# The projection one graph later behind the scores, three query and key products ahead of the context, and the remainder of x made by GpSimd

### Which function is being tuned?

```python
q = heads(x @ Wq + bq); k = heads(x @ Wk + bk); v = heads(x @ Wv + bv)
scores = einsum('bhqd,bhkd->bhqk', q, k) / sqrt(64)
probs = softmax(scores + where(adj, 0, -9e15), axis=-1)
ctx = einsum('bhqk,bhkd->bhqd', probs, v)
h = x + ctx @ Wf + bf
out = (h - mean(h)) / sqrt(var(h) + 1e-5)
```

### What was edited?

TensorE makes the projection in the next slot, right behind the scores, and all three chunks of queries and keys ahead of the context. ScalarE's and VectorE's lists are set in a new order: the casts of v and the exponentials come first, the context's split last. The remainder of x goes from VectorE to GpSimd, first in its slot, with x_in loaded and x_bf made one slot later. The small addition of epsilon becomes a tensor_tensor with a column of constants.

```diff
 # TensorE
             def projection(s):
-                pe.wait_ge(ctx_lo_done, s.at(0))
-                if s.after(2):
-                    pe.wait_ge(resid_done, s.at(-1))
+                pe.wait_ge(ctx_lo_done, s.at(-1))
+                if s.after(3):
+                    pe.wait_ge(resid_done, s.at(-2))
...
             def slot(s):
                 if s.has(0):
                     scores(s)
+                if s.has(-2):
+                    projection(s)
                 if s.has(-1):
                     transposed_probs(s)
                 if s.qk():
-                    qk_products(s, 0)
-                    qk_products(s, 1)
+                    for i in range(CH):
+                        qk_products(s, i)
                 if s.has(-1):
                     context(s)
-                if s.qk():
-                    qk_products(s, 2)
                 if s.has(1):
                     values(s)
-                if s.has(-1):
-                    projection(s)
 # ScalarE
             def slot(s):
+                if s.has(0):
+                    act.wait_ge(v_done, s.at(1))
+                    nc.scalar.copy(v_hi[:, s.half(0), :], b_ps[:, 0:HID]).then_inc(v_hi_done, 1)
+                    for p in range(CH):
+                        exps(s, p)
                 if s.has(-1):
                     for part, cols in enumerate((slice(0, 512), slice(512, 768))):
                         act.wait_ge(pt_done[part], s.at(0))
                         nc.scalar.copy(pt_hi[:, cols], pc_ps[:, cols]).then_inc(pt_hi_done[part], 1)
-                if s.has(0):
-                    exps(s, 0)
                 if s.qk():
-                    qk_biased(s, 0)
-                    qk_biased(s, 1)
-                if s.has(0):
-                    exps(s, 1)
+                    for i in range(CH):
+                        qk_biased(s, i)
+                if s.has(4):
+                    act.wait_ge(xt_done, s.at(5))
...
+                    nc.scalar.copy(xt_hi[...], xt_full[:, s.half(0)]).then_inc(xt_hi_done, 1)
                 if s.has(-1):
                     act.wait_ge(ctx_done, s.at(0))
...                 # ctx_hi, two casts
-                # exps(s, 2); qk_biased(s, 2); xt_hi of graph n+4; v_hi of graph n+1
 # GpSimd
             def slot(s):
-                if s.has(2):
-                    jb = (s.j + 2) % RING
+                if s.has(3):
+                    pool.wait_ge(xt_hi_done, s.at(4))
+                    cols = slice(s.half(1) * TOK, (s.half(1) + 1) * TOK)
+                    nc.gpsimd.tensor_tensor(xt_lo[:, s.parity(3), :, cols], xt_full[:, s.half(1)],
+                                            xt_hi[:, s.parity(3), :, cols].bitcast(F32),
+                                            ALU.subtract).then_inc(xt_lo_done, 1)
+                if s.has(1):
+                    jb = (s.j + 1) % RING
...
```

More of the change, by code:

```diff
@@ L119, in build @@
         minus_half = sb("minus_half", [128, 1])
+        eps_col = sb("eps_col", [128, 1])
         x_in = sb("x_in", [TOK, RING, HID])
@@ L224, in slot @@
                     x_quads_load(s.at(5), jx)
[L225 to L228, removed]
                 if s.has(4):
+                    if s.after(0):
+                        long_met(sp, s, x_loaded[s.j], 16)
+                        sp.wait_ge(x_bf_done, s.at(1))
+                    sp.dma_start(x_in[:, s.j, :], x[s.at(4)]).then_inc(x_loaded[s.j], 16)
                     if s.after(0):
@@ L249, in _ @@
             nc.gpsimd.memset(minus_half[:], -0.5).then_inc(consts_made, 1)
-            pool.wait_ge(consts_made, 1)
+            nc.gpsimd.memset(eps_col[:], EPS).then_inc(consts_made, 1)
+            pool.wait_ge(consts_made, 2)
             pool.wait_ge(out_bias_made, 1)
             def slot(s):
-                if s.has(2):
-                    jb = (s.j + 2) % RING
-                    pool.wait_ge(x_loaded[jb], s.turn(2, RING))
-                    if s.after(2):
-                        pool.wait_ge(resid_done, s.at(-1))
+                if s.has(3):
[6 more added lines that the diff above has]
+                    jb = (s.j + 1) % RING
+                    pool.wait_ge(x_loaded[jb], s.turn(1, RING))
+                    if s.after(3):
+                        pool.wait_ge(resid_done, s.at(-2))
                     nc.gpsimd.tensor_tensor(x_bf[:, jb, :], x_in[:, jb, :], out_bias[:], ALU.add).then_inc(x_bf_done, 1)
@@ L269, in slot @@
                     h = s.half(0)
-                    long_met(pool, s, mean_done, 1)
                     pool.wait_ge(mean_done, s.at(-1))
-                    nc.gpsimd.tensor_scalar(var_eps[:, h:h + 1], mean_var[:, h, 1:2], EPS, None,
+                    nc.gpsimd.tensor_tensor(var_eps[:, h:h + 1], mean_var[:, h, 1:2], eps_col[:],
                                             ALU.add).then_inc(eps_added, 1)
@@ L281, in slot @@
                     nc.gpsimd.tensor_tensor(p, p, r, ALU.mult).then_inc(probs_done, 1)
-            slots(pool, slot, near=range(-1, 6), turns=((RING, 0, 16), (RING, 1, 16)))
+            slots(pool, slot, near=range(-2, 8), turns=((RING, 0, 16), (RING, 1, 16)))
         @block.scalar
@@ L319, in slot @@
                         nc.scalar.copy(pt_hi[:, cols], pc_ps[:, cols]).then_inc(pt_hi_done[part], 1)
-                if s.has(0):
-                    exps(s, 0)
                 if s.qk():
-                    qk_biased(s, 0)
-                    qk_biased(s, 1)
-                if s.has(0):
-                    exps(s, 1)
+                    for i in range(CH):
+                        qk_biased(s, i)
+                if s.has(4):
+                    act.wait_ge(xt_done, s.at(5))
+                    if s.after(0):
+                        act.wait_ge(v_done, s.at(1))
+                    nc.scalar.copy(xt_hi[:, s.parity(0), :, s.half(0) * TOK:(s.half(0) + 1) * TOK],
+                                   xt_full[:, s.half(0)]).then_inc(xt_hi_done, 1)
                 if s.has(-1):
@@ L332, in slot @@
                     last.then_inc(ctx_hi_done, 1)
-                if s.has(0):
-                    exps(s, 2)
-                if s.qk():
[L336 to L345, removed]
             slots(act, slot, near=range(0, 9))
@@ L379, in slot @@
                 if s.has(0):
+                    dve.wait_ge(v_hi_done, s.at(1))
+                    nc.vector.tensor_tensor(v_lo[:, s.half(0), :], b_ps[:, 0:HID],
+                                            v_hi[:, s.half(0), :].bitcast(F32), ALU.subtract).then_inc(v_lo_done, 1)
+                    long_met(dve, s, ident_made, 1)
                     dve.wait_ge(edges_done, s.at(1))
+                    if s.after(1):
+                        dve.wait_ge(exp_done, s.at(0))
+                    dve.wait_ge(scores_done, s.at(1))
+                    for p in range(CH):
+                        masked_max(s, p)
                 if s.has(-2):
@@ L386, in slot @@
                                             ALU.add).then_inc(resid_done, 1)
-                if s.has(0):
[L388 to L393, removed]
+                    dve.wait_ge(resid_done, s.at(-1))
+                    nc.vector.bn_stats(stats[:], resid[:, h, :]).then_inc(stats_done, 1)
+                    long_met(dve, s, ident_made, 1)
+                    dve.wait_ge(stats_done, s.at(-1))
+                    nc.vector.bn_aggr(mean_var[:, h, :], stats[:]).then_inc(mean_done, 1)
+                if s.has(0):
+                    dve.wait_ge(exp_done, s.at(1))
+                    nc.vector.reciprocal(prob_inv[:, s.half(0), :], prob_sum[:, s.half(0), :]).then_inc(inv_done, 1)
+                if s.has(-1):
+                    for part, cols in enumerate((slice(0, 512), slice(512, 768))):
+                        dve.wait_ge(pt_hi_done[part], s.at(0))
+                        nc.vector.tensor_tensor(pt_lo[:, cols], pc_ps[:, cols], pt_hi[:, cols].bitcast(F32),
+                                                ALU.subtract).then_inc(pt_lo_done[part], 1)
+                if s.has(-2):
+                    h = s.half(0)
+                    dve.wait_ge(rstd_done, s.at(-1))
+                    if s.after(4):
+                        dve.wait_ge(stored[h], s.turn(-4, 2))
+                    nc.vector.tensor_scalar(normed[:, h, :], resid[:, h, :], mean_var[:, h, 0:1], rstd[:, h:h + 1],
+                                            ALU.subtract, ALU.mult).then_inc(normed_done, 1)
                 if s.has(4):
@@ L427, in slot @@
                     last.then_inc(ctx_lo_done, 1)
[L428 to L441, removed]
             slots(dve, slot, near=range(-1, 9), turns=((2, -2, 16), (2, -1, 16), (RING, 1, 64)))
@@ L541, in slot @@
                 if s.qk():
-                    qk_products(s, 0)
-                    qk_products(s, 1)
+                    for i in range(CH):
+                        qk_products(s, i)
                 if s.has(-1):
                     context(s)
-                if s.qk():
-                    qk_products(s, 2)
```

(4 more changed lines are left out.)

### Where does the old version spend its time?

One profiled execution on the slowest core, in us unless ns is written; L12 is line 12 of the kernel. 1 busy time (PEld: TensorE's weight loads), 2 busy tenths in 40 slices (PEclk: granted clock), 3 DMA queues, 4 the chain that ended last, 5 costly groups with the idle time before them and its releaser, 6 DMA issues.

```text
span 1257.4 us, 30876 instructions
## 1 busy us (share of the span) xinstructions
PE 1205.5 (96%) x9222; PEld 1131.5 (90%) x9222; DVE 980.7 (78%) x3083; ACT 816.2 (65%) x2693; POOL 458.4 (36%) x647
## 2 busy tenths in 40 slices
PE   3999999999999999999999999999999999999995
PEld 2899999999999999999999999999999999999994
DVE  3687887887887887788788788788788788788775
ACT  2666666666666666666666666666666666666663
POOL 1233333333333333333333333333333333333331
PEclk8999999999999999999999999999999999999997
DMA  7122222222222222222222222222222222222200
GB/s 172 29 65 59 68 67 58 68 67 58 67 68 58 66 69 58 66 70 58 65 70 58 64 70 59 64 71 58 62 68 63 60 70 63 58 70 65 60 25 26
DMA packets 132131, 80.44 MB, mean 64 GB/s; under 512 B 97680, under 2 KB 132112, under 8 KB 132112
## 3 DMA queue, kind: packets, MB, share of 16 engines
q1 hardware_dynamic: 132112, 80.21, 23.9%
HBM read 54.99 MB, written 25.17 MB: 64 GB/s over the span
## 4 chain that ended last, share of the span: by engine, by line
PE 95%; DVE 2%; issue 1%; ACT 1%; SPq 1%; DMA 0%; POOLq 0%; ACTq 0%; POOL 0%; DVEq 0%
PE b_ps L450 9%; PE b_ps L451 9%; PE b_ps L452 9%; PE sc_ps L465 9%; PE pc_ps L476 8%; PE pc_ps L450 6%; PE o_ps L450 6%; PE o_ps L452 5%; PE o_ps L451 5%; PE a_ps L450 4%; PE c_ps L452 4%; PE a_ps L452 4%; PE a_ps L451 4%; PE c_ps L450 4%; PE c_ps L451 4%; PE pc_ps L451 4%
## 5 line engine op out<-in xcount | busy, mean ns | idle before, releaser
L319 ACT CAST pt_hi<-pc_ps 128x512 fp32r<-128x512 f32 (+1 forms) x256 | 110.2, 483 | 326.6 <-PE pc_ps L476 326.6
L301 ACT ACTIVATE probs<-neg_scores,neg_max 128x128 f32<-128x128 f32 x768 | 302.0, 398 | 4.3 <-DVE neg_max L372 1.1
L281 POOL TENSOR_TENSOR probs<-probs,prob_inv 128x768 f32<-128x768 f32 x128 | 188.3, 1471 | 286.1 <-DVE prob_inv L430 286.1
L434 DVE TENSOR_TENSOR xt_lo<-xt_full,xt_hi 128x384 fp32r<-128x384 f32 x128 | 189.5, 1480 | 68.6 <-ACT xt_hi L341 68.6
L259 POOL TENSOR_TENSOR x_bf<-x_in,out_bias 128x384 f32<-128x384 f32 x128 | 129.9, 1015 | 216.7 <-DVE resid L385 197.5
L372 DVE CUSTOM_DVE_ANT_0 neg_scores<-sc_ps,edge_bias 128x128 f32<-128x128 f32 x768 | 172.0, 286 | 1.3 <-PE sc_ps L465 1.1
L419 DVE TENSOR_SCALAR normed<-resid,mean_var,rstd 128x384 f32<-128x384 f32 x128 | 61.4, 480 | 138.3 <-POOL rstd L275 138.3
L425 DVE TENSOR_TENSOR ctx_lo<-pc_ps,ctx_hi 64x384 fp32r<-64x384 f32 x256 | 142.1, 555 | 19.5 <-ACT ctx_hi L331 5.8
L301 ACT ACTIVATION_READ_ACCUMULATOR probs<-neg_scores,neg_max 128x1 f32 x768 | 147.3, 192 | 0.0
L331 ACT CAST ctx_hi<-pc_ps 64x384 fp32r<-64x384 f32 x256 | 121.4, 474 | 25.8 <-PE pc_ps L452 19.3
L450 PE MATMUL o_ps<-wf_hi,ctx_hi 128*128 128x384 f32 x384 | 130.9, 341 | 5.0 <-DVE ctx_lo L425 5.0
(11 more groups left out here) (88 smaller groups left out, 3425.6 us busy)
## 6 DMA issues: line engine op xcount, KB each, us to landing
x_quads<-in_x_dram SPq DMA_DIRECT2D x512, 48.0 KB, 1.8
x_in<-in_x_dram SPq DMA_DIRECT2D x128, 192.0 KB, 2.4
out_dram<-normed SPq DMA_DIRECT2D x128, 192.0 KB, 1.9
adj_in<-in_adj_dram SPq DMA_DIRECT2D x128, 16.0 KB, 2.0
stage_q<-in_L_gnn_Wq_dram SPq DMA_DIRECT2D x4, 144.0 KB, 2.8
stage_k<-in_L_gnn_Wk_dram SPq DMA_DIRECT2D x4, 144.0 KB, 3.5
stage_v<-in_L_gnn_Wv_dram SPq DMA_DIRECT2D x4, 144.0 KB, 4.1
stage_f<-in_L_gnn_Wf_dram SPq DMA_DIRECT2D x1, 576.0 KB, 6.1
```

The source lines that it names most:

```text
L281: nc.gpsimd.tensor_tensor(p, p, r, ALU.mult).then_inc(probs_done, 1)
L301: last = nc.scalar.activation(probs[:, s.half(0), cols], neg_scores[:, cols], ACT.Exp, scale=-1.0, bias=neg_max[:, s.half(0), h:h + 1], ac ...
L434: nc.vector.tensor_tensor(xt_lo[:, s.parity(0), :, cols], xt_full[:, s.half(0)], xt_hi[:, s.parity(0), :, cols].bitcast(F32), ALU.subtract ...
```

### How fast was the old version?

| | |
|---|---|
| time, median of 3 runs | 1258.85 us (1258.71 to 1261.27) |
| profiled execution, its time | 1259.24 us |
| its span in the trace | 1257.4 us |
| granted TensorE clock, mean | 0.992 of full speed |
| busy: PE, DVE, ACT, POOL | 1205.5, 980.7, 816.2, 458.4 us |
| share of PE in the chain that ended last | 95% |

### What did the forecast say?

TensorE, busy 96% of the span, was taken to bound the kernel: its parts' 9.08 us plus 0.07 allowed gave a 9.15 us slot, 0.29 less, 38 us over some 130 slots; predicted 1220 us, between 1202 and 1246.

### What happened to the run time?

The kernel now needs 3.1% less time.

| | before | after |
|---|---|---|
| time, median | 1258.78 us (1258.14 to 1261.27) | 1219.94 us (1218.74 to 1220.86) |
| ratio | | 0.9687, 95% interval 0.9671 to 0.9704 |
| span of the profiled execution | 1257.4 us | 1217.9 us |
| granted TensorE clock, mean | 0.992 | 0.989 |
| one slot, median from scores to scores | 9.45 us | 9.10 us |

The account below looks back on a forecast made before the run.

Parts of the forecast that it names:

- TensorE's gaps as the only thing to gain: TensorE, ahead of the context: some 0.35 us of a slot hang on pt_lo, 0.1 us on projection to scores.
- The floor of TensorE's own parts: TensorE's parts in one slot, with the wait for pt_lo covered by the third chunk, sum to 9.08 us.
- The new ring: Chain from context through ctx_hi, ctx_lo, handoffs, projection, transpositions and three chunks: 9.03 us, as long as TensorE's own sum.
- the 0.07 us allowed for slips: Allowance per slot for small slips between TensorE's sum and the new chain, giving a slot of 9.15 us.
- Some 130 slots: Slots over the whole run: 0.29 us less in each was to give 38 us.
- VectorE rid of the remainder of x: VectorE loses the 1.48 us of xt_lo, which overlaps GpSimd's multiplication; GpSimd gains an operation of x_bf's size, 1.02 us.
- The way to end slower: VectorE: normed waits 0.6 us for GpSimd's rstd, ring about 9.65 us, time 1285 us; chance of slower 0.13.

### Why the prediction came out right, and which terms did not

**TensorE's gaps as the only thing to gain: right.** The prediction said that no matmul goes and only gaps can close, the largest ahead of the context, where TensorE waited for pt_lo, the remainder of the transposed probabilities. Measured, the step from the chunk ahead of the context to the context fell from 1.34 to 1.07 us, and the context itself from 1.14 to 1.02. This is the main cause of the 38.8 us. It is shown from two sides. With the third chunk alone put back behind the context, the changed kernel took 1284.6 us instead of 1219.9, and nearly the whole 0.50 us a slot stood in those two steps. And the kernel before, with nothing but pt_lo moved ahead of the transposition of x on VectorE, took 1234.5 instead of 1260.1 us: two thirds of the gain for one exchange of two operations.

The last third is 0.13 us a slot. Of this, 0.08 is in the context: in the change pt_lo is done 0.73 us before it is needed, where with the exchange alone the context started 0.10 us behind it, and a first matmul behind a wait met that late was 0.08 us longer. The other 0.06 is in the transpositions, whose first matmul was 0.17 us ahead of the second behind the scores and is 0.11 ahead of it behind the projection.

On how to read TensorE's 96%: the Trainium skill, "Perfetto Trace Analysis", section "Identifying the Most-Contended Engine", says that matmul busy time is a poor measure of headroom because matmuls are pipelined, and that the busy share of the weight loads is a better one. This trace agrees on the first: matmuls with records of 0.28 us started 0.12 us apart, and TensorE's busy share went only from 96% to 97% while the time fell by 3.1%. The weight loads stood at 90% before and 92% after, which is little more to go by.

**The floor of TensorE's own parts, 9.08 us a slot: right as a sum.** It measured 9.10 us. Putting the remainder of x back on VectorE (1218.6 us) left it at 9.10, and so did leaving out five sixths of GpSimd's multiplication (1219.0 us). Inside the sum two parts were off in opposite directions, which is luck: the projection took 1.67 us instead of 1.58, since its first matmul, now behind the scores, was 0.28 us ahead of the second and not 0.18, and the transpositions took 0.57 instead of 0.64.

**The new ring (context, its split ctx_hi and ctx_lo, projection, transpositions, three chunks) at 9.03 us, and the 0.07 us allowed for slips: slightly too large.** This is the term of the sum that was mis-sized: with it the slot came to 9.15 us, 0.29 less than before, where 9.10 and 0.35 less were measured. The ring is that close to binding, but below it: with ctx_lo made 0.47 us later by one more subtraction, the slot grew by 0.34 us (1265.6 us), so the ring has 0.13 us to spare and slips inside that cost nothing.

**The ends of the run: left out.** "Some 130 slots" times 0.29 us made 38 us. In truth 127 slots gave 44.3 us and the ends took back 4.8. The two errors, slot too cautious and ends missing, cancelled in large part, so the closeness of 1220 to 1219.94 us is partly luck.

Behind the last scores the run takes 27.3 us instead of 24.1. The projection that now stands ahead of the transpositions is 1.7 us of this, and the exponentials ahead of pt_hi another 0.6: so the context comes 5.7 us after the last scores instead of 3.5. A further 0.8 us is TensorE's clock. The granted clock was 0.50, the lower of its two levels (1.2 GHz), during the whole next projection, which took 3.04 us; before the change it was 0.73 on average there, and the projection took 2.22.

Of the 1.6 us ahead of the first scores, 1.5 are clock as well. From 33.2 to 36.4 us the granted clock was 0.53 in the profile after, and matmuls of 256 columns started 0.21 us apart; before it was 1.00, and they started 0.12 apart. TensorE had idled 2.04 us shortly before, against 1.56. All five profiled kernels that make the remainder of x on GpSimd had such a stretch there, and none of the three that make it on VectorE. With the remainder put back on VectorE the first scores came at 36.1 us instead of 38.5. How the one brings about the other is not shown.

**VectorE rid of the remainder of x: true, and worth nothing.** The prediction listed it without giving it a share. With the remainder back on VectorE, ahead of ctx_lo, the kernel took 1218.6 us. VectorE idles 1.44 us a slot ahead of ctx_lo, and the operation takes 0.60 us there.

**The way to end slower: right place, other cause, no cost.** The prediction feared that normed would wait for rstd and push xt_full, xt_hi and ctx_hi back by 0.6 us. rstd was in time (0.9 us of waiting in the whole run), but normed itself went from 0.48 to 1.14 us: its new place puts it beside GpSimd's multiplication. Those 0.66 us cost nothing. Without most of the multiplication normed took 0.48 us again, the cast ctx_hi started 1.23 us behind the context instead of 1.27, and the time stayed at 1219.0 us.

**Why the projection had to move.** With the chunk ahead of the context but the projection back at the end of its slot, the kernel took 1494.6 us in its one execution, 11.26 us a slot. Only the values were left to cover the split of the context (values to projection 2.66 us instead of 1.58), and nothing long stood between scores and transpositions to cover the exponentials (third chunk to context 2.02 us instead of 1.07).

### What carries over to other kernels?

Measure an in-order tensor engine by the distances between the first matmuls of its parts, not by busy shares: each part that is longer than its matmuls names a wait or a slow start, and a few medians account for the whole slot. Before rebuilding a pipeline, look at the list of the engine that is waited for: moving the awaited operation ahead of one that nobody needs soon brought two thirds of this gain. A new order has to give every split its own cover, and a dose (one operation more in the suspected ring) tells in one run how much slack it has.

### What did the runs show of the hardware?

- Two operations of VectorE depend strongly on what GpSimd does beside them. `normed`, a tensor_scalar with float32 operands in SBUF, took 0.48 us before the change, 1.14 us beside GpSimd's multiplication, and 0.48 us again with five sixths of that multiplication gone. The remainder of x, a tensor_tensor of two operands in SBUF, took 1.50 us in the middle of the run beside it and 0.60 us away from it. With pt_lo moved ahead in the kernel before, the remainder started 0.15 us behind the multiplication's start instead of 0.38 and took 1.75 us; in both kernels it ended about 0.41 us behind the multiplication's end. Operations with an operand in PSUM hardly changed: pt_lo was 0.53 us a piece before and 0.55 after, where most of it runs beside the multiplication, and ctx_lo 0.55 to 0.56 us in every run. The Trainium skill, "SBUF — State Buffer", section "SBUF: two separate sides", says that VectorE, with two inputs in SBUF or in a 2-port mode, and GpSimd take a shared pair of ports for a whole instruction, the later one waiting. The traces agree in outline: both operations ended 0.2 to 0.4 us behind the multiplication. By that rule GpSimd would also wait when it comes second; the addition x_bf, which met the end of normed in the run with the remainder on VectorE, took 1.13 us on average there and 1.01 in the changed kernel.
- The first matmul behind a wait that was met only 0.07 to 0.11 us before had a record of 0.36 (256 columns) or 0.43 us (384), against 0.28 and 0.34 for the others. A step from scores, with 64 rows, to the projection showed the same (0.44 us), though ctx_lo had been done 0.18 us before. As an estimate from these records, each such place is worth about 0.08 us a slot, 10 us of this kernel.
- An additional VectorE operation with a record of 0.55 us moved the one behind it by only 0.47 us: records of successive operations overlap.
- In the profile after, a projection of nine matmuls took 3.04 us at a granted clock of 0.50 and 1.67 us, the median, where the clock was 1.00.
